# Where attention's residual projection is made, how the self loops' logits are made, and which engine does the end's arithmetic

**Trace summary.** How to read it: one execution, slowest core, us unless ns; L and a number is a source line. 1 busy time by engine, 2 the same in 40 slices (tenths; PEclk the granted TensorE clock), 3 DMA queues, 4 the chain that set the end, 5 groups by cost and what they waited for, 6 DMA issues and landing times. The chain is left out here.

```text
span 2638.1 us, 60759 instructions
## 1 busy us (share of the span) xinstructions
PE 2265.6 (86%) x16226; PEld 1862.8 (71%) x16226; DVE 2032.4 (77%) x7382; ACT 1449.7 (55%) x4628; POOL 1523.8 (58%) x1529
## 2 busy tenths in 40 slices
PE   5885869999895888967999999999999998338993
PEld 3674537886662555644899999999999897227993
DVE  8885799999886435156799999999999898874334
ACT  1882004444441222235788888888888787623441
POOL 1236777777771777142777777777777673004541
PEclk9997579999997898989999999999999998568997
DMA  5303433433434237233333333333333443052224
GB/s 179 107 30 104 103 97 98 104 103 102 106 105 137 94 115 225 67 93 121 89 78 77 80 80 78 78 79 80 79 76 80 130 77 94 25 194 68 71 69 164
DMA packets 252454, 259.40 MB, mean 98 GB/s; under 512 B 143396, under 2 KB 202815, under 8 KB 251876
## 3 DMA queue, kind: packets, MB, share of 16 engines
q0 software_dynamic: 57344, 151.11, 20.6%
q1 hardware_dynamic: 191476, 101.18, 13.5%
q10 hardware_dynamic: 3312, 3.28, 0.4%
HBM read 196.38 MB, written 59.06 MB: 97 GB/s over the span
## 5 line engine op out<-in xcount | busy, mean ns | idle before, releaser
L2336 POOL DMA_INDIRECT l_rows<-xl_tab,l_ra x454 | 454.3, 1001 | 149.5 <-issue 97.7
L1031 POOL DMA_INDIRECT room_a<-h_tab,c_rec x432 | 439.2, 1017 | 137.3 <-issue 77.4
L1078 PE MATMUL c_ps<-room_a 128*128 128x256 f32 x864 | 311.2, 450 | 81.6 <-DVE room_a L1360 46.2
L2344 POOL TENSOR_TENSOR l_low<-l_rest 128x520 bf16<-128x520 f32 x227 | 239.8, 1056 | 133.4 <-DVE l_rest L2490 130.8
L1048 ACT ACTIVATE s_cum<-iota_f,c_row_f 128x128 f32<-128x128 f32 x391 | 122.8, 389 | 310.7 <-PE c_ps_s L1116 205.2
L1078 PEld LDWEIGHTS c_ps<-room_a 128*128 128x128 f32 x864 | 161.8, 211 | 180.7 <-DVE room_a L1360 122.4
L2383 ACT ACTIVATE l_val<-l_rows,l_val 128x64 f32<-128x64 f32 x908 | 241.7, 337 | 7.4
L2373 ACT ACTIVATE room_a<-room_a,l_cexp x908 | 241.3, 345 | 1.1 <-issue 1.0
L2408 PE MATMUL l_bank_l<-g_att_d,l_rz 128*128 128x4 f32 x1816 | 241.4, 253 | 0.5 <-ACT l_rz L2395 0.3
L2452 PE MATMUL l_ps_lb<-ident,l_ls 128*128 128x128 f32 x1816 | 236.9, 274 | 0.2 <-DVE l_ls L2514 0.2
L1116 PE MATMUL c_ps_s<-s_cum 128*128 128x272 f32 x782 | 230.3, 392 | 0.0
(11 more groups left out here) (612 smaller groups left out, 6035.8 us busy)
## 6 DMA issues: line engine op xcount, KB each, us to landing
m_w<-in_L_ffn_w SPq DMA_DIRECT2D x16, 1024.0 KB, 7.6
rec_a<-room_a SPq DMA_DIRECT2D x114, 102.0 KB
l_ra<-rec_a SPq DMA_DIRECT2D x227, 51.0 KB, 2.4
e_w<-in_L_ffn_W SPq DMA_DIRECT2D x16, 512.0 KB, 12.5
l_rows<-xl_tab,l_ra POOLq DMA_INDIRECT x454
room_a<-h_tab,c_rec POOLq DMA_INDIRECT x432, 2.8
xrr_tab<-q_xrr SPq DMA_DIRECT2D x25, 256.0 KB, 2.0
e_w<-ye_buf SPq DMA_DIRECT2D x4, 1280.0 KB, 10.8
```

Source lines behind the costliest of these rows:

```text
L1031: pool.indirect_dma_start(rows[:, u, :], None, K["h_tab"], bass.IndirectOffsetOnAxis(ap=rec[:, n % RSLOTS, k, 0:1].bitcast(I32), axis=0)). ...
L1078: pe.matmul(ps[s % NB][:, :], hot[:, u, :], rows[:, s % RU, :], start=True, stop=True).then_inc(s_agg, 1)
L2336: pool.indirect_dma_start(rows[:, u, j, :], None, K["xl_tab"], bass.IndirectOffsetOnAxis(ap=ra[:, u, j, A_SRC:A_SRC + 1].bitcast(I32), axi ...
L2344: pool.tensor_tensor(low[:, r % 2, :], rest[:, r % 2, :], uppers(rest[:, r % 2, :]), ALU.subtract).then_inc(S["low"], 1)
```

**Old kernel.**

| what | us |
|---|---|
| median of three runs (lowest, highest) | 2637.98 (2637.95, 2641.09) |
| profiled execution, from its first to its last instruction | 2638.1 |
| TensorE busy in it | 2265.6 (86%) |
| VectorE busy | 2032.4 (77%) |
| GpSimd busy | 1523.8 (58%) |
| ScalarE busy | 1449.7 (55%) |
| mean granted TensorE clock | 0.913 of full speed |

**Task.**

```python
loop_attr = segment_sum(edge_attr, dst0, N) / maximum(cnt, 1.0)[:, None]
src, dst = concatenate([src0, arange(N)]), concatenate([dst0, arange(N)])
ea = concatenate([edge_attr, loop_attr])
x_l = (x @ W_l + b_l).reshape(N, H, C)          # H = 4 heads of C = 64
x_r = (x @ W_r + b_r).reshape(N, H, C)
e = x_l[src] + x_r[dst] + (ea @ W_e).reshape(-1, H, C)
e = where(e > 0, e, 0.2 * e)
logits = einsum('ehc,hc->eh', e, att)
a = exp(logits - segment_max(logits, dst, N)[dst])
alpha = a / segment_sum(a, dst, N)[dst]
out = segment_sum(x_l[src] * alpha[..., None], dst, N).reshape(N, H * C)
out = out + x @ W_res + bias
return elu(out)
```

**Modification.**

1. In the preparation W_res is not multiplied. The turned tiles of all 25 tiles stay on chip (`g_xt`, 128 x 25 x 2 x 128), W_res is copied to `g_w_res`, and its bias is split in three bfloat16 pieces on three rows of a 65-row tensor `g_b_res`. `xrr_tab`, its 25 stores of 256 KB and its loads are gone, and so is GpSimd's sum; GpSimd makes the second subtraction instead. There are two banks for the turn, and the turn and the normalisation run one tile further ahead.
2. At `EARLY_AT` one chunk of `xl_tab` is loaded instead of two chunks of both tables.
3. At the end TensorE makes e of the self loops in PSUM as it does for edges: two transposing products of x_l, three bfloat16 pieces of x_r and the attributes' part, in pairs of tiles (`pair`); ScalarE takes max(e, 0) and TensorE makes the logits (`logits`). The residual is made there from the turned tiles (`residual`, a chunk at a time) and added from PSUM by VectorE. ScalarE scales x_l of three tiles of five, GpSimd that of two; GpSimd scales all the totals, and makes the last sum to `x`.

```diff
-FIN_CT, FIN_EARLY = 5, 2
+FIN_CT, FIN_EARLY = 5, 1
@@ attend_prepare, GpSimd
-                xr = xrr[:, s % U, 0:D]
-                pool.wait_ge(s_out, 2 * s + 2)
-                pool.wait_ge(s_r1, s + 1)
-                pool.tensor_tensor(xr, xr, xlo[:, s % U, 0:D], ALU.add).then_inc(s_both, 1)
+                pool.wait_ge(s_mid, s + 1)
+                wait(pool, s_lo, s - U + 1)
+                pool.tensor_tensor(rest2[:, s % U, :], rest[:, s % U, :], A["xr_p"][:, s, 1, :], ALU.subtract
+                                   ).then_inc(s_r2, 1)
@@ attend_prepare, TensorE
-                for ps, c0, c1 in ((ps_a[s % NP], 0, 2 * D), (ps_r[s % NP], 2 * D, WIDE)):
+                for ps, c0, c1 in ((ps_a[s % NP], 0, D), (ps_r[s % NP], 2 * D, WIDE)):
...
@@ attend_finish, GpSimd (new)
+            for k in range(NC + 2):
+                if k < NC:
+                    pool.wait_ge(s_co, k + 1)
+                    acc = heads_of(k * CT, CT)
+                    pool.tensor_tensor(acc, acc, spread(co[:, tiles(k), 0, :], HC), ALU.mult).then_inc(s_pm, 1)
+                    some = slice(k * CT + BY_ACT, (k + 1) * CT)
+                    pool.tensor_tensor(by_head(z[:, some, :]), by_head(xl(k * CT + BY_ACT, CT - BY_ACT)[:, :, 0:D]),
+                                       spread(co[:, some, 1, :], HC), ALU.mult).then_inc(s_pm, 1)
+                if k >= 2:
+                    xf, zf = (v[:, tiles(k - 2), :].rearrange("p t d -> p (t d)") for v in (x, z))
+                    pool.wait_ge(s_elu, k - 1)
+                    pool.tensor_tensor(xf, xf, zf, ALU.add).then_inc(s_x, 1)
@@ attend_finish, TensorE (new)
+            def residual(k):
+                for p in range(NPC):
+                    g = PAIRS[k * NPC + p]
+                    wait(pe, s_n, (k - 1) * NPC + p + 1)
+                    pe.matmul(ps_res[p][:, 0:len(g), :], K["ones_b"][0:B_ROWS, :],
+                              A["b_res"][:, :].rearrange("p (o d) -> p o d", o=1).to_broadcast([B_ROWS, len(g), D]),
+                              start=True, stop=False)
+                    for j, tile in enumerate(g):
+                        for i in range(2):
+                            mm = pe.matmul(ps_res[p][:, j, :], A["xt"][:, tile, i, :], A["w_res"][:, i, :],
+                                           start=False, stop=(j == len(g) - 1 and i == 1))
+                    mm.then_inc(s_res, 1)
+            residual(0)
+            turned = 0
+            for k in range(NC + 2):
+                if k < NC:
+                    for n in range(k * NPC, (k + 1) * NPC):
+                        while turned < NEEDS[min(n + 1, len(PAIRS) - 1)]:
+                            turn(turned)
+                            turned += 1
+                        pair(n)
+                        if n >= 1:
+                            logits(n - 1)
+                    if k == NC - 1:
+                        logits(len(PAIRS) - 1)
+                if 2 <= k <= NC:
+                    residual(k - 1)
```

**Forecast.** No engine was taken as full everywhere, so three stretches were priced: preparation -14.6 (two-tile loop), edge loop -7.9 (early loads), end -3.3 (new pipeline). From 2638.0 that is -25.8, 2612 us; range 2597 to 2629.

**Outcome.** The kernel now needs 0.91% less time.

The change makes the kernel faster: 2613.69 us at the median (2611.84 to 2616.68, four runs) against 2639.32 (2637.95 to 2641.09, four runs), a ratio of 0.9909 with a 95% interval of 0.9897 to 0.9921. The forecast was 2612. The profiled execution spans 2613.5 us instead of 2638.1, 24.6 less.

| stretch | before | after | moved | forecast |
|---|---|---|---|---|
| up to the preparation | 1143.72 | 1145.43 | +1.7 | 0 |
| preparation | 104.81 | 82.41 | -22.4 | -14.6 |
| edge loop | 979.79 | 971.70 | -8.1 | -7.9 |
| end | 94.14 | 98.59 | +4.5 | -3.3 |
| the last layer | 315.6 | 315.4 | -0.3 | 0 |

The account below looks back on a forecast made before the run.

Parts of the forecast that it names:

- the mechanism: Edge loop: the record load stands behind the early loads on SP's queue; one load instead of four gives -7.9 us.
- the loop that I described: Preparation: eviction, ScalarE's copies and normalisation, turn, matmul, eviction bound two tiles at 4.64 us, 2.32 a tile.
- 3 us for slow-clock stretches: Preparation: 3 us added for TensorE at the slow clock in the gaps that the arrivals leave.
- three arrivals at 2.6: Preparation: three arrivals remain after tile 3, each delaying by about 2.6 us.
- the tail: Preparation: last eviction to the edge loop's table load falls from 6.08 to 4.1 us, -2.0.
- Plus 3 for slow-clock stretches: End: 3 us for slow clock added to 87.85, giving 90.8 against 94.1, -3.3.
- the waits: End, up to chunk 4's logits: ScalarE's relu behind an older chunk's operations leaves waits of 2.0, 2.0, 3.1 and 3.1 us.
- the clock as a rival: End: TensorE stays at 1.2 GHz, the end 29.3 us longer, 2644.8 us in total; chance 0.13, full case 0.07.
- the 32.6 that I forecast for TensorE: End, chunk 0's to chunk 4's logits: pairs 12.6, logits 9.4, turns 1.0, two chunks' residuals 9.6 us.
- its case of half the end: End: half of it at the slow clock, giving 2628 us in total; chance 0.06.
- half of GpSimd's 10.0: End, after chunk 4's logits: half of GpSimd's other 10.0 us charged, as 5.2, for VectorE held beside it.
- this part: End, from chunk 4's logits to the end: 29.4 us, 24.2 with nothing held and 34.2 with everything held.

Follow-up runs that it names:

- p3: The kernel after with TensorE's turn one tile ahead instead of two, the normalisation still three ahead: 2608.87 us.
- c2: The kernel before with GpSimd's sum of x_l and x_r, and the second store's wait for it, left out of the preparation: 2632.76 us.
- p2: The kernel after with the third piece's subtraction in the preparation back on VectorE instead of GpSimd: 2622.85 us.
- f1: The kernel after with the turn of the attribute pieces and ScalarE's copy of them one pair earlier in the end: 2600.52 us.
- f6: The kernel after with copies one pair earlier and ScalarE's negative relu and exp behind the next chunk's first and second relus: 2598.23 us, ratio 0.9844.

**Why the prediction was right in the sum, and where its steps failed.**

**Edge loop.** Right, -8.1 for -7.9, and by the mechanism: 3860, 1930 and 650 KB ahead of the record load cost 8.2, 2.6 and 0 us. These stalls, read in place, are the firm numbers. The loop as a whole varies by some 5 us among runs that leave it alone (976.3 to 981.4 with the old loads, 969.2 to 974.5 with the new), so part of how close -8.1 came is luck.

**Preparation: the mechanism right, the size wrong.** The period was forecast at 2.32 and is 2.31; p3, where that loop spans three tiles and the period falls to TensorE's own 1.96, bears out the loop that I described. The 7.8 us too few are terms of the sum: 3 us for slow-clock stretches that did not come (the granted clock is 1.00 in every window of the kernel after from 1165 to 1225, where the kernel before has 0.91 to 0.93 up to 1195, as in the window below); three arrivals at 2.6 that cost 2.0, 2.0 and 2.5; the last two tiles 1.7 apart instead of 2.32; the first four tiles, 24.8 us after the block's start instead of the 26.6 that I took; the tail 3.7 instead of 4.1. In the arrivals and the tail stands GpSimd's sum, which I named but did not price beside VectorE: the addition on arrival took 2.01 beside it and 1.48 without, and c2 prices the whole at 5.2. I had counted the sum for its place in the tail alone. The slow-clock stretches are not the sum's: c2, without it, still has them (0.83 from 1215 to 1225). They come back when the subtraction stands on VectorE again (p2); why they stay away in the kernel after, behind waits of about the same length, is open. The window is the kernel before's, the row c2's addition on arrival:

```profile
1185.00:1195.00 10.00, 9.75 (x32) 5.66 (x31) 5.48 (x14) 5.69 (x15) 2.85 (x5) 0.91 0.42 138
```

```profile
1177.24 1.48 DVE L2176 TENSOR_TENSOR x_sb<-x_sb,room_c 128x1280 f32<-128x1280 f32 x1
```

**End: the parts right, one term missed.** "Plus 3 for slow-clock stretches" is the step that failed. I wrote down the waits (2.0, 2.0, 3.1, 3.1; measured 1.6, 1.6, 2.6, 2.6) and the clock as a rival, but did not join them: with the waits goes the slow clock. Each has 7 to 10 us of products at half speed behind it. Of the 56.2 us from the first to the last logits, 8.4 are these waits; with the 32.6 that I forecast for TensorE, some 15 are left for the slow clock, where I had 3 (an estimate from these numbers). f1, with two waits fewer, takes 42.3 us there; f6, with none over 0.33, takes 37.0 at a mean clock of 0.95. The rival ("TensorE stays at 1.2 GHz") came true for some 34 of the 56 us, close to its case of half the end, which I gave 0.06. Two slips in the sum are small beside this: the pairs are counted at 1.40 us and not at the 1.35 read, 0.6 in all, and half of GpSimd's 10.0 is 5.0, not 5.2. By the Trainium skill ("TensorE: Matmul & The Clock Gate", Part 1), activity releases a clock that is throttled by default; the trace agrees in that the clock comes back behind stretches of a busy TensorE, and shows beside it gaps of 1.6 us ahead of two of the falls; it does not bear out busy time as such, by the 23 busy microseconds at 0.50 in the earlier trace rows.

**GpSimd.** 2.9 us for 1280 elements was right for the sum, 2.89. The product takes 2.33 once and 3.51 in the four chunks where VectorE's addition of 1280 elements runs beside it; 512 elements take 1.03 to 2.30 against the 1.3 forecast. VectorE held beside it was charged with 5.2 and shows 1.7 + 2.1 + 1.3 = 5.1 in the three rows above (1.92 for 0.18, 3.54 for 1.48, 2.75 for 1.48); as half of 10.0 was a guess, that is partly luck. The last sum does not lie bare for 2.9: VectorE makes the statistics of the chunk before beside it and waits 1.35, which is most of why this part took 27.1 and not 29.4. The Trainium skill ("SBUF — State Buffer", Who interferes with whom) calls the port that both use an exclusive lock; that is what the 0.18 us operation at 1.92 looks like.

**What to carry to other kernels.**

Price a wait of the matrix engine not by its length but by what runs after it: in the end of this kernel two waits, 3.3 us together, cost 13, so there a small copy moved in front of a long operation on ScalarE's list was worth four times the wait it took away. Read the granted clock behind the wait first: in the preparation of the same kernel longer waits cost no clock. When a pipeline gains a buffer, decide which side runs ahead: with the normalisation three tiles ahead and the turn one, not two, the loop spans three tiles and the matrix engine reaches its own rate (p3). A large transfer in a queue that also feeds a loop should be no larger than the slack of that loop: here 650 KB were hidden and 1930 KB were not.

**What the runs showed of the hardware that was not expected.**

- A gap of 1.63 us in TensorE's work was followed by some 10 us at a granted clock of 0.50 (2217 to 2227 after), in the same products that ran at 1.00 when no gap ahead of them was over 0.15 (f1). But gaps of 2.1 to 2.7 us in the preparation after left the clock at 1.00, and in f6 it fell with no gap over 0.33. In the kernel before, too, a busy TensorE was at 0.50 for 23 us.
- GpSimd and VectorE slow each other by whole operations: a VectorE operation on 128x20 took 1.92 us instead of 0.18, and GpSimd's product 3.51 instead of 2.33.
